# Summing the neighbour counts of up to five tiles in PSUM, and moving the borders between the counted and the gathered tiles

## What was changed

A unit is now a run of 5, 3, 2 or 1 tiles, by position. The matmuls of a run accumulate in PSUM (`start` at its first tile, `stop` at its last), and one instruction adds the sum to `counts`. A unit may cover up to 10 nodes; above 5 it is spread over two banks, so each tile needs two matmuls. The count matrix is fp16 instead of bf16, and its columns in PSUM have the node as the inner index. There are 635 units for the 1600 tiles of stage one (before: 1325 for 1325 tiles), with 2900 build matmuls, and 325 units with 650 matmuls in stage two (before: 975 units). Stage one now has 28 blocks and gathers 1525 tiles; stage two loads 28, builds 13 and gathers 1200 tiles, in 28 passes over the split table where there were 19. The rings of buffers change too: one two-bank buffer in stage two where there were two banks, two in stage one where there were three. The splitting of the input table in stage one is laid out two slots apart instead of three.

```diff
-WIDEST = 5
-RING = 8
+BANK_NODES = 5
+RUNS = ((300, 5, 5), (600, 3, 6), (750, 3, 8), (1050, 3, 10), (1200, 2, 8), (1500, 2, 10), (1600, 1, 6), (1925, 1, 8))
+LONGEST = max(run for _, run, _ in RUNS)
+RING = 7
 SPACING, SPACING_SECOND = 5, 4
 PIECE_STEPS = 15
 CHUNK = 7
 SPLITS = 3
 XCHUNKS = 3
-HOTS, LOWS, BUILDS = 10, 20, 3
-HOTS_SECOND, LOWS_SECOND, BUILDS_SECOND = 8, 10, 2
...
+FIRST_UNITS = 10
+HOTS, LOWS, BUILDS = 20, 15, 2
+HOTS_SECOND, LOWS_SECOND, BUILDS_SECOND = 20, 15, 1
...
-CARRY_MAX = 128.0
+CARRY_MAX = 2048.0 - LONGEST * P
...
+def runs_of(begin, end):
+
+    tile = begin
+    while tile < end:
+        run, width = next((r, w) for until, r, w in RUNS if tile < until)
+        yield tile, run, width
+        tile += run
+    assert tile == end
...
+    starts = [tile for tile, _, _ in runs_of(begin, end)] + [end]
+    edges_of = [min(starts, key=lambda s: abs(s - tiles * sqrt(low + (high - low) * b / blocks))) for b in range(blocks + 1)]
...
-    plan.units = []
-    for b in plan.built:
-        for tile in range(plan.block_at[b], plan.block_at[b + 1]):
-            width = next(w for until, w in widths if tile < until)
-            plan.units += [(tile - begin, o, min(width - o, WIDEST), b) for o in range(0, width, WIDEST)]
-    plan.widest = max(o + w for _, o, w, _ in plan.units)
+    plan.units = [(tile - begin, run, width, next(b for b in plan.built if tile < plan.block_at[b + 1]))
+                  for tile, run, width in runs_of(begin, end)]
...
+            last = j == blocks
+            until = from_ + 16 if last else ends[j + 1]
+            halves = [(from_, until)] if len(left) <= blocks - j + 1 else [(from_, (from_ + until) // 2), ((from_ + until) // 2, until)]
+            for n, (since, to) in enumerate(halves):
+                plan.passes.append((([left.pop(0)] if left else []) + (built if n == 0 else []), since, to - since - 2))
...
-    key_hot = sb("key_hot", [P, hots, WIDEST * plan.his], BF16)
+    node, far, high = sb("node", [P, BODY], FP32), sb("far", [P, BODY], FP32), sb("high", [P, BODY], I32)
+    key, low = sb("key", [P, 2, BODY], FP32), sb("low_part", [P, 2, BODY], FP32)
+    key_hot = sb("key_hot", [P, hots * BANK_NODES * plan.his], BF16)
     low_hot = sb("low_hot", [P, lows, P], BF16)
-    build = [pb(f"build{i}", [P, 512], FP32) for i in range(builds)]
+    build = [pb(f"build{i}", [P, 2, 512], FP32) for i in range(builds)]
...
-        return counts_of(b)[:].bitcast(BF16)
+        return counts_of(b)[:].bitcast(FP16)
...
-            def build_unit(i):
-                u, o, w, b = plan.units[i]
-                columns = w * plan.his
-                pe.wait_ge(key_hot_ready, i + 1)
+            def build_tile(u):
+                i = plan.unit_of[u]
+                begin_, run, w, b = plan.units[i]
+                columns = plan.his // halves_of(w) * w
+                pe.wait_ge(key_hot_ready, u + 1)
                 pe.wait_ge(low_hot_ready, u // TILES + 1)
-                wait_for(pe, copied, i - builds + 1)
-                nc.tensor.matmul(build[i % builds][:, 0:columns], low_hot[:, u % lows, :], key_hot[:, i % hots, 0:columns],
-                                 start=True, stop=True).then_inc(built, 1)
+                if u == begin_:
+                    wait_for(pe, copied, i - builds + 1)
+                for h in range(halves_of(w)):
+                    last = nc.tensor.matmul(build[i % builds][:, h, 0:columns], low_hot[:, u % lows, :], hot_rooms(u)[:, h * columns:(h + 1) * columns],
+                                            start=u == begin_, stop=u == begin_ + run - 1)
+                if u == begin_ + run - 1:
+                    last.then_inc(built, 1)
...
+                w = plan.units[plan.unit_of[chunk * BODY]][2]
...
+                nc.vector.tensor_scalar(hot_rooms(u), t.columns[:, 0:columns], key[:, ring, at:at + 1], None,
+                                        ALU.is_equal).then_inc(key_hot_ready, 1)
...
-                nodes = by_count(b)[:, :, ds(column + o, w) if o else ds(column, w)]
-                nc.vector.scalar_tensor_tensor(nodes, nodes, CARRY_MAX, build[i % builds][:, 0:w * plan.his].rearrange("p (n h) -> p h n", h=plan.his),
-                                               ALU.min, ALU.add).then_inc(copied, 1)
+                nodes = by_count(b)[:, :, ds(column, w)]
+                nodes = nodes.rearrange("p (b h) n -> p b h n", b=halves_of(w))
+                summed_counts = build[i % builds][:, 0:halves_of(w), 0:plan.his // halves_of(w) * w].rearrange("p b (h n) -> p b h n", n=w)
+                nc.vector.scalar_tensor_tensor(nodes, nodes, CARRY_MAX, summed_counts, ALU.min, ALU.add).then_inc(copied, 1)
...
-    first = make_plan(m, 0, 1325, 19, 10, 340, ((300, 2), (640, 3), (940, 4), (1325, 5)), SPACING)
-    second = make_plan(m, 1325, 1825, 18, 18, 232, ((1350, 5), (1750, 6), (1825, 7)), SPACING_SECOND, first)
+    first = make_plan(m, 0, 1600, 28, 14, 290, SPACING)
+    second = make_plan(m, 1600, 1925, 13, 20, 212, SPACING_SECOND, first)
...
-    laid["tile_first"], laid["group_first"] = laid["dst"][::P], laid["dst"][::GROUP]
+    laid["tile_first"], laid["group_first"] = laid["dst"][np.array(first_of_run(edges // P)) * P], laid["dst"][::GROUP]
```

More of the change, by code:

```diff
@@ L35 @@
 XCHUNKS = 3
-HOTS, LOWS, BUILDS = 10, 20, 3
-HOTS_SECOND, LOWS_SECOND, BUILDS_SECOND = 8, 10, 2
-DEPTH_FIRST, DEPTH_SECOND, DEPTH = 10, 8, 10
+FIRST_UNITS = 10
+HOTS, LOWS, BUILDS = 20, 15, 2
+HOTS_SECOND, LOWS_SECOND, BUILDS_SECOND = 20, 15, 1
+DEPTH_FIRST, DEPTH_SECOND, DEPTH = 8, 8, 10
 EDGES_AHEAD, EDGES_RING = 4, 8
 WINDOW_HOTS = 4
+KEY_LINKS = 6
 LOADS = 2
@@ L58, in wait_for, with first_of_run, make_plan @@
     eng.wait_ge(sem, count)
-def make_plan(m, begin, end, blocks, flat, units_by, widths, spacing, before=None):
+def runs_of(begin, end):
[5 more added lines that the diff above has]
+    assert tile == end
+def first_of_run(tiles):
+    first = list(range(tiles))
+    for tile, run, _ in runs_of(0, RUNS[-1][0]):
+        first[tile:tile + run] = [tile] * run
+    return first
+def make_plan(m, begin, end, blocks, flat, units_by, spacing, before=None):
     plan = Names()
@@ L80, in make_plan @@
     low, high = (begin / tiles) ** 2, (end / tiles) ** 2
-    edges_of = [round(tiles * sqrt(low + (high - low) * b / blocks)) for b in range(blocks + 1)]
+    starts = [tile for tile, _, _ in runs_of(begin, end)] + [end]
+    edges_of = [min(starts, key=lambda s: abs(s - tiles * sqrt(low + (high - low) * b / blocks))) for b in range(blocks + 1)]
     plan.block_at = (before.block_at[:-1] if before else []) + edges_of
@@ L84, in make_plan @@
     plan.built = range(plan.loaded, plan.blocks)
-    plan.units = []
-    for b in plan.built:
-        for tile in range(plan.block_at[b], plan.block_at[b + 1]):
-            width = next(w for until, w in widths if tile < until)
-            plan.units += [(tile - begin, o, min(width - o, WIDEST), b) for o in range(0, width, WIDEST)]
-    plan.widest = max(o + w for _, o, w, _ in plan.units)
+    plan.units = [(tile - begin, run, width, next(b for b in plan.built if tile < plan.block_at[b + 1]))
+                  for tile, run, width in runs_of(begin, end)]
+    plan.unit_of = [i for i, unit in enumerate(plan.units) for _ in range(unit[1])]
+    plan.hot_at, at = [], 0
+    for i in plan.unit_of:
+        plan.hot_at.append(at)
+        at += 1 if plan.units[i][2] <= BANK_NODES else 2
+    plan.widest = max(width for _, _, width, _ in plan.units)
     plan.clear_of = P - plan.widest
@@ L95, in cost @@
     def cost(unit):
-        _, o, w, b = unit
-        return w * plan.his * 1.75 + (1150 + 44000 / (plan.block_at[b + 1] - plan.block_at[b]) if o == 0 else 600)
+        _, run, w, b = unit
+        return run * (430 + 0.22 * w * plan.his + 15000 / (plan.block_at[b + 1] - plan.block_at[b])) + 410 + 0.68 * w * plan.his
     total, done, plan.slot_of = sum(cost(unit) for unit in plan.units), 0.0, []
+    since = 0 if before else FIRST_UNITS
     for unit in plan.units:
-        plan.slot_of.append(int(done / total * units_by))
+        plan.slot_of.append(since + int(done / total * (units_by - since)))
         done += cost(unit)
@@ L376, in vector @@
         dve.wait_ge(iota_spread, 1)
-        then(nc.vector.tensor_copy(t.columns[:], t.iota_ps[:]))
+        then(nc.vector.tensor_scalar(t.columns[:, 0:512], t.iota_ps, 1.0, None, ALU.add))
+        then(nc.vector.tensor_scalar(t.columns[:, 512:], t.iota_ps, 513.0, None, ALU.add))
         then(nc.vector.tensor_copy(t.iota[:], t.iota_ps[:, 0:P]))
@@ L411, in tensor @@
         pe.wait_ge(iota_float, 1)
[L412 removed]
+        nc.tensor.matmul(t.iota_ps, t.ones_row[:], iota_f[:], start=True, stop=True).then_inc(iota_spread, 1)
         pe.wait_ge(identity_ready, 1)
@@ L997, in sum_neighbours @@
     counted = sb("counted", [P, 3, 2, BODY], I32)
-    node, high = sb("node", [P, BODY], FP32), sb("high", [P, BODY], I32)
```

(69 more changed lines are left out.)

7 lines of the change are left out of this document (3 added, 4 removed).

## What the kernel has to compute

```python
def _mean_agg(h, src, dst, deg_inv):
    summed = jax.ops.segment_sum(h[src], dst, num_segments=N_NODES)
    return summed * deg_inv[:, None]
...
    h = _sage_conv(x, src, dst, deg_inv, W_self1, W_neigh1, b1)
    h = jax.nn.relu(h)
    h = _sage_conv(h, src, dst, deg_inv, W_self2, W_neigh2, b2)
...
x = _layernorm(x + _L0_gnn_ref(...), axis=-1)
x = _layernorm(x + _L1_gnn_ref(...), axis=-1)
```

## The kernel as it stood

| what | value |
|---|---|
| time, median of 3 runs | 9778.77 us (9771.71 to 9782.21) |
| time of the profiled execution | 9750.89 us |
| its span | 9747.4 us |
| mean granted TensorE clock, share of full | 0.768 |
| busy: PE / DVE / POOL / ACT | 68% / 47% / 62% / 22% |

### Profiler output for the unedited kernel

The page is one execution under the profiler, slowest core; times in us unless marked ns, Lnnn a source line. Parts: engine busy times, 40 slices in busy tenths (PEclk is TensorE's granted clock), DMA queues, the critical chain, the costliest instruction groups (busy, mean ns, idle before and its releaser), DMA issues. The chain is left out here.

```text
span 9747.4 us, 123000 instructions
## 1 busy us (share of the span) xinstructions
PE 6581.6 (68%) x35236; PEld 4996.9 (51%) x35236; DVE 4588.0 (47%) x11003; ACT 2178.6 (22%) x3200; POOL 6038.0 (62%) x6232
## 2 busy tenths in 40 slices
PE   3566666666765666677756777777777777777777
PEld 2444444444443455455545555555555565555555
DVE  6776666666635666665523223333333333333333
ACT  1111111111110000000002333333333333333333
POOL 6666666666645555555556666666666666666665
PEclk9856777777767888787767777877777777777778
DMA  2334445555644555555543333333333333333333
GB/s 73 98 120 132 147 155 170 177 180 176 200 142 150 166 168 176 173 177 179 177 124 107 112 112 111 117 111 114 110 115 119 108 120 116 112 117 113 120 110 96
DMA packets 559460, 1315.72 MB, mean 135 GB/s; under 512 B 151967, under 2 KB 365363, under 8 KB 535108
## 3 DMA queue, kind: packets, MB, share of 16 engines
q1 hardware_dynamic: 359585, 899.34, 27.2%
q0 software_dynamic: 199200, 408.36, 15.1%
HBM read 1194.62 MB, written 112.57 MB: 134 GB/s over the span
## 5 line engine op out<-in xcount | busy, mean ns | idle before, releaser
L1577 POOL DMA_INDIRECT messages_rows<-y_d,src_idx x3125 | 2990.8, 957 | 1702.1 <-issue 877.8
L1061 POOL DMA_INDIRECT sum_x_rows<-in_x,sum_x_edges x1800 | 1778.5, 988 | 1023.0 <-issue 491.3
L1061 POOL DMA_INDIRECT sum_z_rows<-z_d,sum_z_edges x1300 | 1267.3, 975 | 943.9 <-PE sum_z_win L1147 367.8
L1626 PE MATMUL messages_p_msg<-Wm_e,messages_gated 128*128 128x128 f32 x6250 | 1122.2, 342 | 752.1 <-DVE messages_rows L1702 459.4
L1626 PEld LDWEIGHTS messages_p_msg<-Wm_e,messages_gated 128*128 128x128 f32 x6250 | 985.0, 243 | 1076.2 <-issue 1039.1
L1702 DVE TENSOR_TENSOR messages_rows<-messages_p_msg,messages_rows 128x640 f32<-128x640 f32 x625 | 513.5, 822 | 1752.5 <-remote 1223.4
L1348 DVE SCALAR_TENSOR_TENSOR sum_x_counts<-sum_x_counts,sum_x_build 128x490 f32 (+3 forms) x1325 | 874.2, 660 | 703.4 <-remote 295.1
L1633 PE MATMUL messages_p_edge<-messages_hid,We 128*128 128x320 f32 x2500 | 1011.6, 538 | 240.7 <-DVE messages_gated L1707 127.3
L1643 PEld LDWEIGHTS messages_win<-messages_hot,messages_rows 128*128 128x128 f32 x6250 | 937.7, 218 | 234.5 <-issue 161.9
L1160 PE MATMUL sum_x_build<-sum_x_key_hot,sum_x_low_hot 128*128 128x490 bf16 (+3 forms) x1325 | 519.5, 392 | 792.5 <-DVE sum_x_counts L1348 399.3
L1643 PE MATMUL messages_win<-messages_hot,messages_rows 128*128 128x64 f32 x6250 | 901.4, 294 | 86.5 <-issue 74.1
(11 more groups left out here) (246 smaller groups left out, 8710.2 us busy)
## 6 DMA issues: line engine op xcount, KB each, us to landing
messages_when<-in_edge_weight SPq DMA_DIRECT2D x125, 1600.0 KB
sum_x_split<-x_parts_d SPq DMA_DIRECT2D x266, 675.5 KB
sum_z_split<-z_parts_d SPq DMA_DIRECT2D x266, 675.5 KB
messages_attr<-in_edge_attr SPq DMA_DIRECT2D x125, 800.0 KB
counts_d<-sum_x_counts SPq DMA_DIRECT2D x19, 3136.0 KB
sum_z_counts<-counts_d SPq DMA_DIRECT2D x38, 1568.0 KB
messages_rows<-y_d,src_idx POOLq DMA_INDIRECT x3125
sum_x_rows<-in_x,sum_x_edges POOLq DMA_INDIRECT x1800
```

Source lines behind the costliest of these rows:

```text
L1061: nc.gpsimd.indirect_dma_start(out=rows[:, s % depth, j, :], out_offset=None, in_=table, in_offset=bass.IndirectOffsetOnAxis(ap=edges[:, b ...
L1577: nc.gpsimd.indirect_dma_start(out=rows[:, g % DEPTH, j, :], out_offset=None, in_=d["y"], in_offset=bass.IndirectOffsetOnAxis(ap=t.src_idx ...
L1626: last = nc.tensor.matmul(msg[:, j * P:(j + 1) * P], gated[:, g % GATEDS, j * P:(j + 1) * P], t.Wm_e[:], start=True, stop=True)
```

## On the chip

New time over old: 0.9603, so faster.

| | before | after |
|---|---|---|
| time, median | 9780.49 us (10 runs) | 9398.05 us (9 runs, 9349.16 to 9423.19) |
| span of the profiled execution | 9747.4 us | 9386.6 us |
| mean granted TensorE clock, share of full | 0.768 | 0.799 |

The ratio is 0.9603, 95% interval 0.9585 to 0.9621: the change makes the kernel about 380 us faster. 9360 us were predicted, in a range of 9150 to 9600.

The account below looks back on a forecast made before the run. No engine was taken as full; the slot (one gathered group, its counting, DVE-PE hand-offs) sets the pace. Slots removed save 590 us, longer slots cost 170, so 420 us less: 9360 us, range 9150 to 9600.

Parts of the forecast that it names:

- loses 170 us of that again: Stages one and two: denser remaining slots were charged 140 us in stage one and 30 us in stage two.
- The slots that go: Gathered tiles taken away: 275 x 1.54 = 424 us in stage one, 100 x 1.66 = 166 us in stage two, about 590 us.
- 140 us were charged: Stage one: PE stays below full, but each slot gets longer; 140 us charged.
- 400 to 500 us of net TensorE work: Stage one: 1575 more build and 882 more product matmuls, overlapping, net of the windows that go.
- a reason to be slower: Denser slots fill PE and extra table passes push DMA queues; slots over a quarter longer give about 9850 us; slower 0.11.
- VectorE "stays level": Stage one: DVE work unchanged, since additions are fewer but each is wider, 738 ns at 490 columns.
- Fewer hand-offs: DVE and PE: 635 additions instead of 1325 in stage one, 325 instead of 975 in stage two; no us given.
- 30 us were charged: Stage two: four more products and 28 table passes instead of 19, more DMA, less on DVE; 30 us charged.

## Review

### Why the prediction was right

The kernel was to become about 420 us faster: it gives up 375 gathered tiles, worth 590 us at the pace of before, and loses 170 us of that again because the slots that are left get denser. It became 382 us faster (9780.49 to 9398.05 us). The mechanism held: slots went, and those that stayed got longer. That the number came so near is partly luck. The sum charged too little for the longer slots and gave the cheaper counting no figure at all, and these two errors nearly cancelled.

**Main cause.** The gain comes from tiles that are counted instead of gathered, and in stage one this pays only because several tiles are summed in PSUM first. With the old borders put back and all else new, the kernel took 9607 us: the cheaper counting alone gave 145 us of the 366 us by which the two stages got shorter in the traces, the moved borders the other 221 us (89 in stage one, 132 in stage two). With the new borders but one addition per tile it took 9636 us: stage one was then 2972 us from its first gather to that of stage two, 250 us longer than with the change and 86 us longer than before. So the borders moved without the sums lost time in stage one. That kernel has the new, shallower rings too (two build buffers for three, rows of 8 groups for 10); how much of the 86 us is theirs is not shown.

**The slots that go.** The forecast was 424 us in stage one and 166 us in stage two, the tiles no longer gathered times the pace of before. The run with the old borders, worked out in the same way, comes near: a gather passed each 1.517 us there in stage one and 1.581 us in stage two, so the borders take away 275 x 1.517 = 417 us and 100 x 1.581 = 158 us.

**What comes back in stage one was charged too low.** 140 us were charged. Against the old borders the moved ones lengthen the slots of stage one by 1525 x (1.730 - 1.517) = 325 us; against the kernel before, whose pace was 1.555 us, it is 267 us. The stage became 165 us shorter, not 284. The working behind the charge was off as well. 400 to 500 us of net TensorE work were expected; the busy time of TensorE in the stage rose by 149 us (1758 to 1907) with 1704 more matmuls, one taking 170 ns of it where it took 185, at a granted clock of 0.83 against 0.75. Nor does TensorE's work alone set the slot: leaving out 725 of the 2900 build matmuls took 99 us off TensorE and shortened the stage by 25 us. No run took away the 882 added product matmuls.

**The reads of the split table were left out of the sum for stage one.** 28 blocks instead of 19 mean 28 passes over the table there too. The forecast had them only as a reason to be slower. TensorE's wait for chunks rose from 25 to 138 us, and with all reads but the first three chunks taken away the stage was 102 us shorter. This is the largest part that a run took away; how much of it the kernel before paid already, with its 19 passes, was not measured.

**VectorE "stays level" was right in sum and wrong per slot.** Additions and both kinds of one-hots took 1512 us in stage one before and 1517 us after. But there are 305 slots for it instead of 360, so each has 18% more. Adding only the first bank of each two-bank sum took 244 us off VectorE and shortened the stage by 54 us. That is 0.22 us for each us taken off, as with the build matmuls on TensorE (0.25): in a lockstep of the two, time freed on one mostly turns into a wait, here for the next build and the next window. With the half additions and without the table reads the stage was 180 us shorter.

**Fewer hand-offs.** The forecast named them as relief and gave them no term in its sum. The cheaper counting, with 460 additions where there were 1325, was worth 76 us in stage one and 69 us in stage two at the old borders, together with the new rings. At the new borders, between one addition per tile and the sums, the waits of the build matmuls for VectorE fall from 664 to 266 us, and the stage is 250 us shorter. VectorE's busy time falls too (2181 to 1938 us), so the count of hand-offs and the work were not separated by that run alone. That the half additions took as much busy time off VectorE, 244 us, with all hand-offs left, and gave only 54 us speaks for the count. It is not shown by itself: the additions' own row lost 469 us of work between one addition per tile and the sums, and 259 us with the half additions.

**Stage two was better than forecast.** 30 us were charged. The moved border did lengthen the slots there by 1200 x (1.605 - 1.581) = 29 us; but the cheaper counting, which the sum left out, had shortened the stage by 69 us, so that against the kernel before the pace even improved, from 1.634 to 1.605 us. VectorE's busy time fell from 1244 to 837 us, and the DMA, at a share of 0.70 instead of 0.51, cost little: without the later table reads the stage was 20 us shorter.

So by the traces the sum should have read 145 us for the cheaper counting (forecast: nothing), 575 us for the slots that go (590) and 354 us for those that get longer (170), which gives 366 us.

**What stays open.** With half of the two-bank additions and the later table reads both taken away, stage one still ran at 1.612 us per gather. That is 87 us over 1525 gathers above the pace of the kernel before, which had later reads and full additions. What makes up these 87 us is not shown. The uneven spread of the runs over the slots, the added product matmuls, and the shallower rings are candidates that no run tried at the new borders; at the old borders the same rings went with a pace of 1.517 us, better than before.

The Trainium skill, "VectorE: DVE Perf Modes", section "The perf-mode tier table", puts `tensor_scalar` on bf16 data in SBUF into the 4x mode. The same page of the Trainium skill, section "Why PSUM operands drop a tier", holds an operand of fp32 in PSUM to 1x. The trace agrees with the ratio of the two: a one-hot (2-byte data in SBUF) took 376 ns at 588 columns and 477 ns at 980, 0.26 ns for each more column, and an addition from PSUM took 687 ns at 490 columns and 1206 ns at 980, in a second bank, 1.06 ns for each, about four times as much. So one-hots over twice the columns cost little more, 370 ns at 490 columns and 477 ns at 980.

### What to carry to other kernels

When engines follow one static order of slots, multiply what a change removes by the slot's present length, and then ask what lengthens the slots that are left, per slot and not in sum: the work that was moved, and also every read that is made once per block. A relief that is named should get a number too: here a relief without a number made up for a price that was charged at half of its size. Summing in PSUM over several steps before one engine reads the result paid here, where two engines go in lockstep; the runs speak for the hand-offs that it takes away as the reason, more than for the work. Two edits that look like one (cheaper steps, and more of them) should be measured apart: in the two stages the one alone gave 145 us and the other 112 us of 366 us, and the other lost time in stage one.

### What the runs showed of the hardware

- An addition into fp16 counts gets slower when its innermost run is short, at the same number of columns. Left: 98 rows of n nodes (one tile to a run, n of 5, 4, 3). Right: 49 rows of 2n (first bank only). 490 columns: 739 and 687 ns; 392: 678 and 587 ns; 294: 661 and 513 ns. The order of the columns in PSUM made no such difference at 490 columns: 738 ns before (node outside, bf16 counts) and 739 ns with the node inside and fp16 counts.
- PE's granted clock was higher where PE had more to do: 0.75 in stage one before, with 9527 matmuls in 2889 us, and 0.83 after, with 11231 in 2725 us. 882 more product matmuls of 385 columns raised the busy time of their row by 66 us (641 to 707).
- Twice the DMA traffic hardly touched the gathers of stage two. The queues moved 236 GB/s there with the table reads and 102 GB/s without, at 1.605 and 1.589 us per gather, and the window matmuls waited for gathered rows only once, for 23 us, in both. In stage one, where the products waited for chunks of the table, it was 1.730 us per gather at 192 GB/s and 1.667 us at 97 GB/s.
